# Soft-MoE block of a vision tower: logits from transposed residuals with a row scale, a constant row made by gelu's bias, four outputs summed on TensorE, and a new order of work

## What was changed

- `turn_tokens` transposes the residual `h1` in place of the unit `xn`, and `logits` takes the transposed residual. So that the mean drops out, the mean over the channels is taken from the slots once (`slot_means`, `center_slots`).
- The scale per token comes in afterwards: `scale_rows` spreads it over 32 rows by a product with the identity, and `scaled_logits` multiplies the logits with it on VectorE. `unit` stays, for the slot inputs.
- The row for the bias `b_up`: the bias of gelu is 8 in that row, gelu(8) is taken as 8, and the mask has 1/8 there. The addition of `one` is gone.
- For images 1, 3, 5 and 7 `carry` puts `h1` into the PSUM bank of the output with a product with the identity, `combine` adds to it, and ScalarE copies the sum out. The last store is issued by ScalarE. The outputs have other banks.
- The order of the calls is new on every engine, and so are the numbers of `keep_warm` products. The load of the bias `b_tok` comes one load later, and ScalarE's table of exp is loaded first of all.

```diff
-        mask[32 * (n % 4):32 * (n % 4) + HID + 1, n // 4, n, :] = 1.0
-        one[32 * (n % 4) + HID] = 1.0
+        mask[32 * (n % 4):32 * (n % 4) + HID, n // 4, n, :] = 1.0
+        mask[32 * (n % 4) + HID, n // 4, n, :] = 1.0 / BIAS_UNIT
...
+        b_dn[at + HID, i] = BIAS_UNIT
...
-        Y = (V[0], V[1], I, J)
+        Y = (V[0], V[1], I, J, V[0], A[0], I, A[1])
...
             def store(n):
-                sp.wait_ge(s_o, n + 1)
+                if n in ACT_OUT:
+                    sp.wait_ge(s_o_act, ACT_OUT.index(n) + 1)
+                else:
+                    sp.wait_ge(s_o, n // 2 + 1)
                 sp.dma_start(out_v[:, n, :, :], h1[:, n, :, :]).then_inc(s_stored, 16)
...
# GpSimd
             crossed(5)
-            roots(0)
             crossed(6)
             crossed(7)
+            roots(0)
             roots(1)
...
# ScalarE
-            def turned_units(n):
+            def turned_tokens(n):
                 act.wait_ge(s_xt, n + 1)
                 if n >= QI:
                     act.wait_ge(s_lp, 1)
-                nc.scalar.copy(xn_t[n % QI][:, :, :], halves_of(turn_bank(n), CH, TOK)).then_inc(s_xnt, 1)
+                nc.scalar.copy(h1_t[n % QI][:, :, :], halves_of(turn_bank(n), CH, TOK)).then_inc(s_xnt, 1)
...
-                nc.scalar.copy(lg[g][0:m, :], F[g][0][0:m, 0:TOK]).then_inc(s_lg, 1)
+                nc.scalar.copy(lr[g][0:m, :], F[g][0][0:m, 0:TOK]).then_inc(s_lr, 1)
...
+            def output_out(n):
+                act.wait_ge(s_Y, n + 1)
+                nc.scalar.copy(h1[:, n, :, :], halves_of(Y[n], HALF, DIM)).then_inc(s_o_act, 1)
...
# ScalarE, the order at the end
+            slots_out(0)
+            combine_out(0)
             slots_out(1)
             gelu(0)
-            combine_out(0)
-            y_out(0)
             gelu(1)
             combine_out(1)
+            y_out(0)
             y_out(1)
+            output_out(1)
+            output_out(3)
+            output_out(5)
+            output_out(7)
+            store_last()
...
# VectorE
+            def scaled_logits(g):
+                dve.wait_ge(s_lr, g + 1)
+                dve.wait_ge(s_row, FFN[g][-1] + 1)
+                m = 32 * len(FFN[g])
+                nc.vector.tensor_tensor(lg[g][0:m, :], F[g][1][0:m, 0:TOK], lr[g][0:m, :], ALU.mult).then_inc(s_lg, 1)
...
-                nc.vector.tensor_scalar(hid1[g][:, :, 0:b * NP], hid[g][:, :, 0:b * NP], one, None,
-                                        ALU.add).then_inc(s_hid1, 1)
-                dve.wait_ge(s_hid1, g + 1)
...
+            def center_slots():
+                dve.wait_ge(s_smean, 1)
+                nc.vector.tensor_tensor(slots_c[:, :, :], slots_n[:, :, :],
+                                        S[1][0:CH, 0:SLOTS].unsqueeze(1).to_broadcast([CH, 2, SLOTS]),
+                                        ALU.subtract).then_inc(s_slotc, 1)
...
# TensorE
-            def turn_units(n):
+            def turn_tokens(n):
                 g = group_of(n)
-                if n < ACT_UNITS:
-                    pe.wait_ge(s_xn_act, n + 1)
-                else:
-                    pe.wait_ge(s_xn, n - ACT_UNITS + 1)
+                pe.wait_ge(s_h1, n + 1)
...
+            def scale_rows(n):
+
+                g = group_of(n)
+                b = FFN[g].index(n)
+                pe.wait_ge(s_s2, norm_of(NORMS2, n) + 1)
+                pe.wait_ge(s_xnt, FFN[g][-1] + 1)
+                for c in range(2):
+                    at = c * HALF
+                    last = mm(F[g][1][32 * b:32 * b + 32, at:at + HALF],
+                              scale2[:, n, c:c + 1].to_broadcast([HALF, 32]), ident[0:HALF, 0:HALF])
+                last.then_inc(s_row, 1)
...
+            def carry(n):
...
+                for c in range(2):
+                    mm(Y[n][0:HALF, c * DIM:(c + 1) * DIM], ident[0:HALF, 0:HALF], h1[:, n, c, :],
+                       start=(c == 0), stop=False)
...
-                    last = mm(Y[n % QI][0:HALF, c * DIM:(c + 1) * DIM], c_t[g][at, c, :], y[g][at, :])
+                    last = mm(Y[n][0:HALF, c * DIM:(c + 1) * DIM], c_t[g][at, c, :], y[g][at, :],
+                              start=(n not in ACT_OUT), stop=(n not in ACT_OUT or c == 1))
...
# TensorE, the order of the embedding
             embed(3)
+            embed(4)
+            embed(5)
             forward(0)
-            embed(4)
+            embed(6)
             forward(1)
             values(0)
+            embed(7)
             forward(2)
             values(1)
-            embed(5)
-            embed(6)
-            embed(7)
             forward(3)
```

More of the change, by code:

```diff
@@ L46 @@
 HID = DIM // NE
+BIAS_UNIT = 8.0
 FFN = ((0, 1, 2, 3), (4, 5, 6, 7))
@@ L54 @@
 ACT_UNITS = 5
+ACT_OUT = (1, 3, 5, 7)
 DVE_CROSS = (0, 4)
@@ L184, in build @@
         slots_n = sb("slots_n", [CH, 2, SLOTS])
+        slots_c = sb("slots_c", [CH, 2, SLOTS])
+        mean_of = sb("mean_of", [CH, CH])
         halves = sb("halves", [128, 2, 2, 2])
@@ L226, in build @@
         xn = sb("xn", [HALF, IMAGES, 2, DIM])
-        xn_t = [sb(f"xn_t{i}", [CH, 2, TOK]) for i in range(QI)]
+        h1_t = [sb(f"h1_t{i}", [CH, 2, TOK]) for i in range(QI)]
         groups = range(len(FFN))
+        lr = [sb(f"lr{g}", [128, TOK]) for g in groups]
         lg = [sb(f"lg{g}", [128, TOK]) for g in groups]
@@ L264, in build @@
         s_fill, s_slot, s_slotpow = [sem(n) for n in ("s_fill", "s_slot", "s_slotpow")]
+        s_smean, s_slotc, s_row, s_lr = [sem(n) for n in ("s_smean", "s_slotc", "s_row", "s_lr")]
+        s_o_act = sem("s_o_act")
         s_warm, s_chi, s_clo, s_xhi, s_xlo, s_xlo_pool, s_emb, s_h = [sem(n) for n in (
@@ L284, in build @@
             "s_lt", "s_cmax", "s_csub", "s_cexp", "s_csum", "s_crec", "s_cn", "s_cp", "s_ct")]
-        s_xsp, s_xsn, s_xst, s_xs, s_dnp, s_gelu, s_hid1, s_blk, s_upp, s_y, s_Y = [sem(n) for n in (
-            "s_xsp", "s_xsn", "s_xst", "s_xs", "s_dnp", "s_gelu", "s_hid1", "s_blk", "s_upp", "s_y", "s_Y")]
+        s_xsp, s_xsn, s_xst, s_xs, s_dnp, s_gelu, s_blk, s_upp, s_y, s_Y = [sem(n) for n in (
+            "s_xsp", "s_xsn", "s_xst", "s_xs", "s_dnp", "s_gelu", "s_blk", "s_upp", "s_y", "s_Y")]
         s_o = sem("s_o")
@@ L356, in _ @@
                 load_chunk(1, j)
+            load_chunk(2, 0)
             sp.dma_start(b_tok[:, :], tok_b).then_inc(s_btok, 16)
-            for j in range(NCH):
-                load_chunk(2, j)
+            load_chunk(2, 1)
+            load_chunk(2, 2)
             load_x(3)
@@ L369, in _ @@
             sp.dma_start(pack_sb[:, LATE:], pack[:, LATE:]).then_inc(s_pack, 16)
-            for n in range(IMAGES):
+            for n in range(IMAGES - 1):
                 store(n)
@@ L437, in _ @@
             value_weights_low()
+            rstd(1)
+            patches_low(5)
             sums(0)
-            rstd(1)
+            sums(1)
             rstd(2)
-            sums(1)
+            rstd(3)
             sums(2)
-            patches_low(5)
-            rstd(3)
+            rstd(4)
             slot_roots()
-            rstd(4)
+            rstd(5)
             sums(3)
             sums(4)
-            rstd(5)
-            rstd(6)
             sums(5)
             sums(6)
+            rstd(6)
             sums(7)
@@ L590, in _ @@
             act.wait_ge(s_fill, 1)
+            load_table(ACT.Exp, 0)
             tok_weights_high(0)
@@ L607, in _ @@
             patches_high(5)
+            normed(0)
+            normed(1)
+            patches_high(6)
+            patches_high(7)
             spectra_high(0)
-            normed(1)
             normed(2)
             spectra_high(1)
[L612 to L615, removed]
+            values_out(0)
             normed(3)
@@ L618, in _ @@
             normed(5)
-            values_out(0)
+            spectra_high(2)
+            normed(6)
             values_out(1)
             spectra_high(3)
-            normed(6)
+            values_out(2)
             spectra_high(4)
-            values_out(2)
             values_out(3)
+            spectra_high(5)
             normed(7)
-            spectra_high(5)
+            values_out(4)
             heads_exp(0)
+            values_out(5)
             soft_out(0)
             spectra_high(6)
-            values_out(4)
+            spectra_high(7)
             coefs(0)
-            spectra_high(7)
-            values_out(5)
             values_out(6)
@@ L640, in _ @@
             soft_out(1)
+            turned_tokens(0)
             coefs(1)
@@ L643, in _ @@
             mixed_sine(3)
+            turned_tokens(1)
             mixed_sine(4)
             mixed_sine(5)
+            turned_tokens(2)
             mixed_sine(6)
+            turned_tokens(3)
+            unit(0)
             mixed_sine(7)
-            unit(0)
             unit(1)
+            logits_out(0)
+            turned_tokens(4)
+            turned_tokens(5)
             unit(2)
             unit(3)
[L652 to L655, removed]
+            turned_tokens(6)
```

(173 more changed lines are left out.)

75 lines of the change are left out of this document (26 added, 49 removed).

## The program it belongs to

```python
h = patches(x) @ tok_W + tok_b                       # (64, 196, 192)
# attention, 12 heads of 16: one score per token and head, applied as a rolled (circular) matrix
xl = layernorm(h);  z_star = softmax(xl @ W_A over tokens)
out[i] = sum_j z_star[(j - i) % N] / N * (xl @ W_V)[j]
h1 = h + out @ W_proj + b_proj
# soft mixture of experts, 8 experts of 4 slots
X  = layernorm(h1);  Xn = X / (|X| + 1e-6)           # per token
sp = slot_params / (|slot_params| + 1e-6) * scale    # per slot, over the 192 channels
logits = Xn @ sp                                     # (tokens, 32)
D = softmax(logits over tokens);  C = softmax(logits over slots)
X_tilde = D.T @ Xn                                   # slot inputs
H = gelu(X_tilde @ W_down[n] + b_down[n])            # per expert, 24 hidden
Y_tilde = H @ W_up[n] + b_up[n]
result = h1 + C @ Y_tilde
```

## Baseline

| what | value |
|---|---|
| median of 3 runs | 101.65 us (101.19 to 112.75) |
| the profiled execution's own time | 101.76 us |
| its span on the slowest core, core 1 | 100.0 us (cores 98.0 to 100.0) |
| PE, TensorE products | 91.0 us busy, 91% |
| DVE, VectorE | 68.3 us, 68% |
| ACT, ScalarE | 47.9 us, 48% |
| POOL, GpSimd | 45.1 us, 45% |
| chain that ended last | PE 68%, DMA 9%, SPq 6%, DVE 5%, ACT 5% |
| granted TensorE clock, 0 to 92 us, 92 to 100 us | 1.00, 0.82 of full |

### Profiler output for the unedited kernel

One profiled execution on the slowest core, in us unless ns is written; L12 is line 12 of the kernel. 1 busy time (PEld: TensorE's weight loads), 2 busy tenths in 40 slices (PEclk: granted clock), 3 DMA queues, 4 the chain that ended last, 5 costly groups with the idle time before them and its releaser, 6 DMA issues.

```text
span 100.0 us, 2475 instructions; the slowest of 8 cores (98.0 to 100.0 us)
## 1 busy us (share of the span) xinstructions
PE 91.0 (91%) x945; PEld 85.2 (85%) x945; DVE 68.3 (68%) x221; ACT 47.9 (48%) x118; POOL 45.1 (45%) x54
## 2 busy tenths in 40 slices
PE   5979999299999999999999999999999999979930
PEld 5969999199999999988988989999999987957720
DVE  0066874798449985835286748999997983883870
ACT  0575462948448309494563312111189775873100
POOL 4000003296994987394059944689666410000000
PEclk9999999999999999999999999999999999999995
DMA  2989999999600000000000000000000000000384
GB/s 62 205 220 272 283 292 305 328 247 337 246 13 3 0 7 0 0 3 0 0 7 0 0 0 0 3 0 7 0 3 0 0 7 0 0 7 0 106 238 138
DMA packets 4955, 8.34 MB, mean 83 GB/s; under 512 B 480, under 2 KB 4064, under 8 KB 4944
## 3 DMA queue, kind: packets, MB, share of 16 engines
q1 hardware_dynamic: 4944, 8.20, 27.6%
HBM read 6.99 MB, written 1.20 MB: 82 GB/s over the span
## 4 chain that ended last, share of the span: by engine, by line
PE 68%; DMA 9%; SPq 6%; DVE 5%; ACT 5%; issue 1%; DVEq 0%; ACTq 0%
PE bank L1025 64%; DMA x_raw<-in_x 9%; SPq L346 4%; PE bank L1191 3%; DVE h L862 2%; DVE x_lo L685 1%; ACT L580 1%; SPq L353 1%; ACT x_hi L474 1%; DVE hid_blk L856 1%; ACT hid L569 1%; DVE spec_lo L729 1%; ACT xs_t L562 1%; DVE hid L850 1%; ACT spec_hi L498 0%
## 5 line engine op out<-in xcount | busy, mean ns | idle before, releaser
L1025 PE MATMUL bank<-w_tok_hi,x_hi 128*98 128x192 f32 x96 | 23.3, 258 | 2.6 <-DVE x_lo L685 1.8
L1025 PE MATMUL bank<-w_tok_lo,x_hi 128*98 128x192 f32 x96 | 22.7, 252 | 0.0
L1025 PE MATMUL bank<-w_tok_hi,x_lo 128*98 128x192 f32 x96 | 22.7, 252 | 0.0
L1025 PEld LDWEIGHTS bank<-w_tok_hi,x_hi 128*98 128x98 f32 x96 | 15.2, 163 | 3.5 <-DVE x_lo L685 2.0
L388 POOL TENSOR_TENSOR rstd<-var,neg_halves 98x2 f32<-98x2 f32 (+1 forms) x7 | 7.6, 1080 | 17.7 <-issue 13.6
L1025 PEld LDWEIGHTS bank<-w_tok_lo,x_hi 128*98 128x98 f32 x96 | 15.0, 163 | 0.0
L1025 PEld LDWEIGHTS bank<-w_tok_hi,x_lo 128*98 128x98 f32 x96 | 15.0, 163 | 0.0
L1025 PE MATMUL bank<-w_tok_hi 128*98 128x192 f32 x97 | 14.4, 273 | 0.0
L412 POOL TENSOR_TENSOR u_spec<-v_own,v_cross 98x384 f32<-98x384 f32 x8 | 8.2, 1025 | 8.4 <-DVE v_own L751 8.0
L1025 PE MATMUL bank<-w_p,mix 96*98 96x192 f32 (+1 forms) x64 | 11.9, 327 | 0.0
L1025 PEld LDWEIGHTS bank<-w_tok_hi 128*98 128x98 f32 x97 | 10.9, 164 | 1.0 <-issue 0.9
(11 more groups left out here) (113 smaller groups left out, 203.4 us busy)
## 6 DMA issues: line engine op xcount, KB each, us to landing
x_raw<-in_x SPq DMA_DIRECT2D x5, 588.0 KB, 11.0
x_raw<-in_x SPq DMA_DIRECT2D x9, 196.0 KB, 6.1
out<-h SPq DMA_DIRECT2D x8, 147.0 KB
w_tok<-in_w_tok SPq DMA_DIRECT2D x3, 192.0 KB, 4.3
pack<-in_pack SPq DMA_DIRECT2D x1, 514.0 KB, 11.8
pack<-in_pack SPq DMA_DIRECT2D x1, 428.8 KB, 13.0
w_p<-in_w_p SPq DMA_DIRECT2D x1, 192.0 KB, 11.1
pack<-in_pack SPq DMA_DIRECT2D x1, 162.0 KB, 9.3
```

The lines of the kernel that those rows point to most:

```text
L1025: return nc.tensor.matmul(dst, lhsT, rhs, start=start, stop=stop)
```

## On the chip

Run time went up by 4.7%.

The changed kernel took 106.23 us (median of 4 runs, 106.15 to 106.83) against 101.78 us before (median of 4, 101.19 to 112.75). The ratio is 1.0471, with a 95% interval of 1.0405 to 1.0536. Some executions, like the one of 112.75 us, fall into a slower state, and the ratios leave these out, so they differ a little from the quotients of the medians. Forecast were 98.9 us and a faster kernel.

A forecast was written before the change was run, and what follows sets the result against it. The prediction took VectorE to set the pace in attention and the second group's chain to count behind the last residual. It summed 101.65 - 2.4 (up to y) - 0.4 (behind y) = 98.85 us, predicting 98.9, range 97.2 to 100.9.

The forecast's parts named there:

- Step 1: Embedding and attention stages: VectorE sets the pace and its work stays, the embedding only changes order; counted as nothing.
- Step 2: Behind the last residual: only the row scale waits for the power; logits at about 81.8 us in place of 84.6.
- Step 3: From logits to y: of the 2.8 us gained 2.2 survive, as VectorE becomes the queue before the scaled slot inputs.
- Step 4: Chain of the second group: dropping the addition for gelu's constant row, 0.24 us, gains about 0.25 us more.
- Step 5: Behind y: four VectorE additions beside four ScalarE copies replace eight additions, carried residuals add products; gain 0.4 us.
- The named way to the other side: Embedding or attention stage: the new order makes a wait of 3 us or more, giving back the whole gain: 102 us.

## Afterwards

### Why the prediction was wrong

**The main cause.** The new order of the calls, on engines that take their lists strictly in turn, makes results that are ready early wait for calls that stand ahead of them. With every engine's list back in its old order and all new operations kept, the kernel took 103.72 us, 1.0222 of the kernel before in place of 1.0471. The places that count as the kernel stands are those behind the last residual. With one multiply on VectorE and a few products on TensorE moved there, and twelve fillers (products that nobody reads) fewer, it took 104.48 us, 1.0224. With only the two groups of four images put back in alternation, and 17 fillers fewer, it was 1.0285, and with only the outputs put back 1.0334. With all three, and the embedding and attention in their old order, it was 0.9958, at 101.48 us. The shares overlap and don't add up, and what the fillers have of them was not measured apart. The new operations cost something too: in the old order's places they still made the 2.2% above. There two carried residuals stood for 1.4 us on TensorE right ahead of the logits of group two, which came 1.7 us later than before.

The forecast had nothing up to the last residual, 2.4 us less from there to the experts' outputs of group two (y, in what follows), and 0.4 less behind. The traces have, in the medians of the cores, 2.4 more, 0.9 less and 2.4 more. All three terms missed, and the middle one alone has its sign right.

**Step 1, the order of the embedding and attention stages counts nothing: wrong, a term put at nothing.** The last residual ended at 79.18 us in place of 76.75. The delay arose in two places, 1.2 us between the first and the second residual and 1.0 between the fifth and the sixth. The argument that VectorE sets the pace there was incomplete: from 60 to 70 us it was busy 8.63 of 10 us after, for 9.32 before, and the stage was slower. What the delay costs depends on what stands behind it. The old order of these stages alone brought the residual back to 76.64, and the kernel took 106.97 us all the same (1.0538); that run also put the first products of group one behind the last projection, so it isn't the price of the delay alone. With the multiply and the row products moved, on the other hand, the stretch from the last residual to the end was 21.6 us, for 22.6 before, and the kernel was still 2.2% slower: what was left is of the size of the delay. That is read from the traces; no run takes the delay away there and changes nothing else. Which of the moved calls make it was not isolated.

**Step 2, only the row scale waits for the power, and the logits follow it by 0.85 us (a row product, which spreads the scale over 32 rows, and a multiply): wrong.** From the last scale to the logits of group two it took 2.6 us (83.20 to 85.82). One row product costs about what was estimated, 0.45 us from start to start for 0.4; but the four of the group stood scattered between fillers and transposes of the other group. Set in one row they are cheap, and the logits came 1.0 us behind the scale. The scale itself was late too, 4.0 us behind the last residual in place of 3.5. The multiply of group one stood on VectorE ahead of the statistics of the last image and held them: 0.95 us in the kernel after, and 3.36 us once the last residual came earlier. The Trainium skill, page "Perfetto Trace Analysis", section "Tensor Engine Instruction (MATMUL, LD_WEIGHTS)", says that ACT, DVE and GPSIMD are strict FIFO. The traces agree: for these 3.36 us VectorE started nothing, although the statistics behind the waiting multiply had had their input since the residual.

**Step 3, of the 2.8 us that the logits gain 2.2 survive up to y: wrong.** Measured from the last residual, 0.9 us were gained (15.6 us for 16.5). The forecast named VectorE as the queue, but left out that group one now waits for group two. The slot inputs of group one were ready at 89.12 in place of 84.82, because the new list of TensorE puts them behind the transposed weights of group two. Then no output can be combined while group two is still in its experts. With all these places put right, where the logits of group two came 1.3 us earlier than in the kernel before, its slot inputs came only 0.1 us earlier and those of group one 0.15 later. In that trace ScalarE makes normed tokens (the units) between the steps of the logits, and the copy that the slot inputs of group one need stands behind them; that these hold it is read from the places, and no run moved them alone. The forecast counted the units as work of VectorE and did not ask what waits for them.

**Step 4, 0.25 us for the dropped addition: not measured alone.** The addition is gone from the chain of group two. No run took the constant row apart from the rest.

**Step 5, the tail gains 0.4 us: wrong in sign.** From y of group two to the last output it took 4.78 us, before 2.93, and from there to the end 3.67, before 3.14. The forecast saw that the products end 0.9 us ahead of the last addition and took that for slack; but all eight combinations now start after the experts of both groups. With the groups in alternation again the two stretches together were 6.0 us, as before, in place of 8.5. Two smaller things come with it: one combination waits 0.70 us for the bank that VectorE has to free, and the last carried residual adds 0.83 us to TensorE's queue right ahead of the last combination, twice the 0.4 that was estimated. With all eight outputs on VectorE and no carried product, the two stretches were 7.56 us in place of 8.45.

**The named way to the other side** was a wait in the embedding or attention stage of 3 us or more, to 102 us. A delay of 2.4 us was there, short of that, and the kernel ended 4.2 us above 102, because the other two terms missed as well.

### What to carry to other kernels

A value that is ready earlier is worth nothing until each in-order queue that its consumers stand in has been walked through: look at what stands ahead of it on every engine, and above all for a call that waits for another engine ahead of one that is ready. When a costly step is taken off one path, follow its other readers; here the units stayed needed and only moved. And two interleaved groups are best kept so when their lists are rewritten: here the waits of one group were what the other group's work filled. A repair early in the kernel that changes nothing may still be needed: a wait further on can hide it until that wait is gone.

### What the runs showed of the hardware

- Row products (98 by 98 into 32 output rows, four instructions each): one alone between other kinds of products held TensorE for 0.45 us from start to start (84.68 to 85.13), two in a row for 0.47 (80.10 to 80.57), both in the kernel after, and all four of a group in a row for 0.51 (78.10 to 78.61, in the kernel with all parts put back). So four cost hardly more than one. With only the rows put first it was 0.76 (83.02 to 83.78); there the last scale came at 83.27, after the first of them had started. The Trainium skill, page "TensorEngine Tiling (Array Packing)", section "Key Properties", says that changing the tiling mode drains TensorE, while different tiles can work in parallel. The numbers fit both, and no run here tells the price of a drain from products that run beside each other.
- A row of eight VectorE additions of 98 by 384 took 3.81 us, 0.48 each. With four of them and four ScalarE copies of the same size beside them, the stretch from y to the last output was no shorter (4.78 us, for 4.39 with eight additions). A residual of 98 by 384 carried into PSUM by a product with the identity held TensorE for 0.83 us from start to start (97.86 to 98.69).
